# NF4 planes in 2048-column units on 32x32 TensorE tiles, weights stored turned for the feed forward, attention without plane work

### What is the reference?

```python
def block(x):
    x = x + layernorm(attention(layernorm(x)))       # 32 heads of 32, causal, alibi
    return x + layernorm(feed_forward(layernorm(x)))

def nf4_quant_dequant(w):                            # blocks of 64 along the rows of w
    flat = w.reshape(-1, 64)
    absmax = max(abs(flat), axis=1)
    idx = searchsorted(bounds, flat / absmax)        # 15 bounds, 16 codes
    return (NF4_CODE[idx] * absmax).reshape(w.shape)

def feed_forward(x):                                 # w1, w2: (2752, 1024), w3: (1024, 2752)
    gate, up = x @ dq(w1).T, x @ dq(w2).T
    return (silu(gate) * up) @ dq(w3).T
```

### What does the change do?

The weights are dequantised in 33 units of 128x2048 (22 of w1 and w2, 11 of w3), whose host layout is permuted so that the dequantised unit comes out of PSUM already turned. A plane is added up by 16 matmuls of 32x32 tiles with 512 columns, where a plane of half the size took 4 matmuls of 64x64. VectorE makes 8 planes of a unit and ScalarE 7. The block maxima now go over partitions: one maximum per column group on VectorE, 2 transposes, a small maximum and a reciprocal of 256 columns on VectorE, 4 transposes, a copy by ScalarE, and a trip through DRAM for the factor of the last multiplication. In the feed forward, stored parts of 128x1024 are split from SBUF without transposes, in 6 slots; the down products have 256 columns, not 512. Attention has its own list of events, without plane work, with scores of head m beside exp of m-1 and turns of m-2; 17 units and the planes of the next one's first pieces come ahead of it, the rest behind. The q, k, v weights are split in 24 chunks of 128 outputs, in 4 slots. The presets of ScalarE's planes move to GpSimd, and planes start only once the first layer norm is done.

```diff
-WC = 256
-WCH = D // WC
...
+WC = P
+CHUNKS = D // WC
+VC = 2 * WC
+V_CHUNKS = D // VC
 QB = 64
-NB = D // QB
-TILES12 = 2 * FT
-TILES = TILES12 + FT
+C4, T2, NN = 4, 2, 256
+KSLOTS = 4 * T2
+EIGHT = QB // (C4 * T2)
+NB = P // EIGHT
+UNITS12 = FT
+W3_SB = 2
+W3_UNITS = FT // T2
+UNITS = UNITS12 + W3_UNITS
+DC = D // NN
...
-MAKERS = ("ADA", "DAD", "ADA", "DAD", "ADA")
-PER_PIECE = len(MAKERS[0])
+MAKERS = ("DA", "DA", "DA", "DA", "DA", "DA", "DA", "D")
 PIECES = len(MAKERS)
-BATCH_ENDS = (2, 4)
+BATCHES = ((0, 1), (2, 3), (4, 5), (6, 7))
+BATCH_AFTER = (3, 5, 7, 9)
...
+CUT_UNIT = 17
+CUT = CUT_UNIT * PIECES + BATCH_AFTER[0] + 1
...
         if m < HEADS:
             add("scores", m)
             add("peak", m)
+        if m == HEADS - 1:
+            add("scores_done")
+        if 0 < g < HG and i == 3:
+            for e in ("inverse_out", "finish"):
+                add(e, g - 1)
+        if g > 0 and i == 1:
+            add("inverse", g - 1)
         if 0 < m <= HEADS:
-            turned(m - 1, (0, 1))
-        if m < HEADS:
-            add("exp", m)
-        if 0 < m <= HEADS:
-            turned(m - 1, (2,))
-        if g > 0 and i == 0:
-            add("inverse", g - 1)
-            if g + 1 < HG:
-                add("heads", g + 1)
-        if g > 0 and i == 1:
+            add("exp", m - 1)
+        if 2 <= m < HEADS + 2:
+            for x in range(3):
+                add("prob_turn", m - 2, x)
...
+    work = projections()
+    first = work.index(("ln_low", TT - 1))
+    spread(work, CUT - 1, first, len(work))
+    piece()
+    assert state["piece"] == CUT
+    events.remove(("sum", CUT_UNIT, 0))
+    events.extend(attention())
+    work = feed_forward()
+    spread(work, ALL_PIECES + 4, work.index(("out_products", 2)), work.index(("split", PARTS - 6)))
+    assert state["piece"] == ALL_PIECES + 4
     return events
...
-                                  apply_absolute_value=True).then_inc(self.top_ready, 1)
-    def inverses(self, dve, n):
-        s = n % self.RAW
+        wait(dve, self.tops_turned, n)
+        self.nc.vector.reduce_max(self.peaks[:, :], self.raw[:, s, :].rearrange("p (c n t) -> p n c t", c=C4, t=T2), AX.XY,
+                                  apply_absolute_value=True).then_inc(self.peaks_ready, 1)
...
+    def turn_peaks(self, pe, n):
...
+        for h in range(2):
+            cols = slice(h * P, (h + 1) * P)
+            op = self.nc.tensor.transpose(self.psum[:, self.TOP_BANK, cols], self.peaks[:, cols], self.ident[:, :])
+        op.then_inc(self.peaks_turned, 1)
...
+    def tops(self, dve, n):
+        dve.wait_ge(self.peaks_turned, n + 1)
+        wait(dve, self.unit_ready, n)
+        self.nc.vector.reduce_max(self.top[:, :], self.psum[:, self.TOP_BANK, 0:NN].rearrange("p (b e) -> p b e", e=EIGHT),
+                                  AX.X).then_inc(self.top_ready, 1)
         dve.wait_ge(self.top_ready, n + 1)
...
-        self.nc.vector.reciprocal(self.inv[:, s, :], self.safe[:, s, :]).then_inc(self.inv_ready, 1)
+        wait(dve, self.tops_turned, n)
+        self.nc.vector.reciprocal(self.eightfold(self.inv), self.repeated(self.safe)).then_inc(self.inv_ready, 1)
...
+    def turn_tops(self, pe, n):
+        pe.wait_ge(self.inv_ready, n + 1)
+        pe.wait_ge(self.unit_ready, n + 1)
+        for kind, of in enumerate((self.inv, self.unit_top)):
+            for h in range(2):
+                op = self.nc.tensor.transpose(self.psum[:, self.TOP_BANK, kind * NN + h * P:kind * NN + (h + 1) * P],
+                                              of[:, h * P:(h + 1) * P], self.ident[:, :])
+        op.then_inc(self.tops_turned, 1)
...
     def scale(self, pool, n):
         s = n % self.RAW
-        pool.wait_ge(self.inv_ready, n + 1)
-        blocks = self.raw[:, s, :].rearrange("p (b k) -> p b k", k=QB)
-        self.nc.gpsimd.tensor_tensor(blocks, blocks, self.inv[:, s, :].unsqueeze(2).broadcast_to([P, NB, QB]),
-                                     ALU.mult).then_inc(self.scaled, 1)
...
-                    wait(pe, self.rescaled, n)
-                for c in range(2):
-                    for r in range(2):
-                        op = self.nc.tensor.matmul(self.psum[self.half(c), self.BANK + r, :],
-                                                   self.steps[self.half(r), self.bound(*at), :],
-                                                   plane[self.half(r), c * self.COLS:(c + 1) * self.COLS],
-                                                   start=first, stop=last)
-                op.then_inc(self.summed, 1)
+    def add(self, pe, n, batch):
...
+            wait(pe, self.rescaled, n)
...
+                for r in range(P // self.TILE):
+                    rows = slice(r * self.TILE, (r + 1) * self.TILE)
+                    op = self.nc.tensor.matmul(self.psum[c * self.TILE:(c + 1) * self.TILE, self.BANK + r, :],
+                                               self.steps[rows, ORDER[b], :], plane[rows, c * CH:(c + 1) * CH],
+                                               start=b == 0, stop=b == NQ - 1)
+            op.then_inc(self.summed, 1)
     def rescale(self, dve, n):
         dve.wait_ge(self.summed, (n + 1) * NQ)
-        dve.wait_ge(self.tops_turned, 4 * (n + 1))
-        if n >= self.DQ:
-            dve.wait_ge(self.spilled[n % self.DQ], 32 * (n // self.DQ))
-        blocks = lambda a: a.rearrange("p r (b k) -> p (r b) k", k=QB)
-        top = self.top_turned[:, n % self.RAW, :, :].rearrange("p r b -> p (r b)").unsqueeze(2).broadcast_to([P, NB, QB])
-        self.nc.vector.scalar_tensor_tensor(out=blocks(self.dq[:, n % self.DQ, :, :]),
-                                            in0=blocks(self.psum[:, self.BANK:self.BANK + 2, :]), scalar=CODE_OFFSET,
-                                            in1=top, op0=ALU.add, op1=ALU.mult).then_inc(self.rescaled, 1)
...
-        SCORES, TURN_BANK, TURN_BANKS, OUT = 0, 3, 2, 5
+        SCORES_0, SCORES_1, TURN_BANKS, OUT = (0, 3), 1, (4, 6, 7), 5
         HEAD_LOADS = 16 * 8
-        TAKER = "DAA"
+        TAKER = ("DAA", "DDA")
...
-                    elif e == "turn":
-                        n = at[0]
-                        pe.wait_ge(back_in[n % BACK], 16 * (n // BACK + 1))
...
-                        turn(turn_pair(n), back[:, n % BACK, :]).then_inc(turned, 1)
...
                     elif e == "gate_up":
...
-                        if n == 0:
-                            pe.wait_ge(x2_lo, OT)
-                        wait(pe, multiplied, f - 1)
-                        accumulate(k.psum[:, GATE_UP + f % 2, w * OWN:(w + 1) * OWN],
-                                   [(a[:, n % SPLIT, t * P:(t + 1) * P], b[:, t, :]) for t in range(KT)
-                                    for a, b in three((f_hi, f_lo), (x2t_hi, x2t_lo))]).then_inc(gate_summed, 1)
...
+                        if n == 0 and part == 0:
+                            pe.wait_ge(x2_lo, 2 * OT)
+                        tiles = (0, 1) if w == 0 else (part,)
+                        of_d = (part,) if w == 0 else (0, 1)
...
+                        for t2 in tiles:
+                            f = 2 * j + t2
+                            if n % 2 == 0 and part == 0:
+                                wait(pe, multiplied, f - GATE_BANKS + 1)
+                            op = accumulate(k.psum[:, f % GATE_BANKS, w * OWN:(w + 1) * OWN],
+                                            [(a[:, (2 * n + t) % SLOTS, r * NN + t2 * P:r * NN + (t2 + 1) * P], b[:, t * 4 + r, :])
+                                             for t in of_d for r in range(4) for a, b in three((f_hi, f_lo), (x2t_hi, x2t_lo))],
+                                            first=of_d[0] == 0, last=of_d[-1] == 1)
+                        op.then_inc(gate_summed, 1)
                     elif e == "down":
-                        f, o = at
-                        n = TILES12 + f
...
-                            op = accumulate(k.psum[:, 2 * o + h, :],
-                                            [(a[:, f, o * P:(o + 1) * P], w[:, n % SPLIT, h * CH:(h + 1) * CH])
...
+                        v, part = at
+                        n = UNITS12 + v
+                        pe.wait_ge(lo_ready, 2 * n + part + 1)
+                        if v == 0 and part == 0:
...
+                        for o in range(OT):
+                            for dc, tile, slot in terms:
+                                t, r = divmod(slot, 4)
+                                for a, w in three((h_hi, h_lo), (f_hi, f_lo)):
+                                    op = nc.tensor.matmul(Y_BANK(o, dc), a[:, tile, o * P:(o + 1) * P],
+                                                          w[:, (2 * n + t) % SLOTS, r * NN:(r + 1) * NN],
+                                                          start=tile == DOWN_ENDS[dc][0] and a is h_hi and w is f_hi,
+                                                          stop=tile == DOWN_ENDS[dc][1] and a is h_lo)
```

(260 more changed lines are left out.)

614 lines of the change are left out of this document (334 added, 280 removed).

### What does the profiler show before the change?

How to read it: one execution, slowest core, us unless ns; L and a number is a source line. 1 busy time by engine, 2 the same in 40 slices (tenths; PEclk the granted TensorE clock), 3 DMA queues, 4 the chain that set the end, 5 groups by cost and what they waited for, 6 DMA issues and landing times. The chain is left out here.

```text
span 1042.5 us, 21755 instructions; the slowest of 8 cores (1035.0 to 1042.5 us)
## 1 busy us (share of the span) xinstructions
PE 887.8 (85%) x8448; PEld 662.2 (64%) x8448; DVE 781.2 (75%) x1204; ACT 787.7 (76%) x914; POOL 257.2 (25%) x364
## 2 busy tenths in 40 slices
PE   2779999999999965666776796489999999989995
PEld 2557888766666743445555463268878887856674
DVE  8777877787887884556656479789899888867744
ACT  3647887888999895666765688479898989868841
POOL 2323324322424240101101043312223223222200
PEclk9769999999999986898877898699999999989999
DMA  9524655554666659845541353365666655546441
GB/s 250 149 66 120 202 154 144 169 169 145 216 200 202 217 164 248 196 104 138 144 117 43 82 166 117 143 203 169 184 192 194 191 173 176 162 128 196 129 135 41
DMA packets 67461, 165.19 MB, mean 158 GB/s; under 512 B 7328, under 2 KB 21344, under 8 KB 67360
## 3 DMA queue, kind: packets, MB, share of 16 engines
q1 hardware_dynamic: 67360, 163.81, 54.1%
HBM read 112.93 MB, written 50.86 MB: 157 GB/s over the span
## 5 line engine op out<-in xcount | busy, mean ns | idle before, releaser
L495 ACT ACTIVATE nf_act_plane<-nf_raw,bounds 128x1024 fp8e4<-128x1024 f32 x528 | 565.8, 1143 | 87.7 <-PE psum L531 77.4
L505 DVE TENSOR_SCALAR nf_dve_plane<-nf_raw 128x1024 f16<-128x1024 f32 x462 | 324.9, 747 | 0.0
L461 POOL TENSOR_TENSOR nf_raw<-nf_raw,nf_inv 128x1024 f32<-128x1024 f32 x66 | 126.0, 1909 | 644.7 <-DVE nf_inv L455 644.7
L531 PE MATMUL psum<-nf_act_plane,steps 64*64 64x512 f16 x2112 | 212.5, 392 | 22.9 <-DVE nf_dq L546 22.9
L531 PE MATMUL psum<-nf_dve_plane,steps 64*64 64x512 f16 x1848 | 186.7, 393 | 1.0 <-DVE nf_dve_plane L505 1.0
L546 DVE SCALAR_TENSOR_TENSOR nf_dq<-psum,nf_top_turned 128x1024 f32<-128x1024 f32 x66 | 79.5, 1205 | 72.3 <-PE psum L531 69.9
L474 POOL TENSOR_SCALAR nf_top_turned<-nf_top 64x8 f32<-64x8 f32 x264 | 115.2, 436 | 32.3 <-POOL nf_raw L461 14.5
L1003 PE MATMUL psum<-ident,probs 128*128 128x128 f32 x384 | 69.7, 327 | 57.9 <-DVE probs_t L1283 44.5
L531 PEld LDWEIGHTS psum<-nf_act_plane,steps 64*64 64x64 f16 x2112 | 63.7, 110 | 80.0 <-issue 31.7
L1338 DVE TENSOR_TENSOR f_lo<-psum,f_hi 128x1024 fp32r<-128x1024 f32 x66 | 80.3, 1217 | 43.1 <-ACT f_hi L1168 43.1
L1273 DVE CUSTOM_DVE_ANT_0 probs<-psum,mask 128x512 f32<-128x512 f32 x64 | 59.3, 954 | 64.3 <-PE psum L992 64.0
(11 more groups left out here) (97 smaller groups left out, 1547.9 us busy)
## 6 DMA issues: line engine op xcount, KB each, us to landing
nf_raw<-in_w SPq DMA_DIRECT2D x66, 512.0 KB, 4.6
dq_dram<-nf_dq SPq DMA_DIRECT2D x132, 256.0 KB, 3.5
back<-dq_dram SPq DMA_DIRECT2D x66, 512.0 KB, 4.9
w_raw<-in_wqkv SPq DMA_DIRECT2D x24, 512.0 KB, 5.9
ks<-k_hi_dram SPq DMA_DIRECT2D x16, 512.0 KB
rows<-in_x SPq DMA_DIRECT2D x8, 512.0 KB, 4.1
v_dram<-v_part SPq DMA_DIRECT2D x16, 256.0 KB, 3.1
k_hi_dram<-k_hi SPq DMA_DIRECT2D x8, 512.0 KB, 3.3
```

Of the source, the lines that this page charges most:

```text
L461: self.nc.gpsimd.tensor_tensor(blocks, blocks, self.inv[:, s, :].unsqueeze(2).broadcast_to([P, NB, QB]), ALU.mult).then_inc(self.scaled, 1)
L495: self.nc.scalar.activation(signs, self.raw[:, n % self.RAW, :], ACT.Sign, bias=self.bounds[:, b:b + 1], scale=-UNTIE if b < ZERO else UNT ...
L505: self.nc.vector.tensor_scalar(self.dve_plane[:, q % self.BY_DVE, :], self.raw[:, n % self.RAW, :], BOUNDS[b], STEP_VALUE[b], ALU.is_le if ...
L531: op = self.nc.tensor.matmul(self.psum[self.half(c), self.BANK + r, :], self.steps[self.half(r), self.bound(*at), :], plane[self.half(r), ...
```

### How fast was the old version?

| | value |
|---|---|
| median of 2 runs | 1043.89 us |
| profiled execution's own time | 1044.49 us |
| its span, slowest core | 1042.5 us |
| PE busy | 887.8 us (85%) |
| DVE busy | 781.2 us (75%) |
| ACT busy | 787.7 us (76%) |
| POOL busy | 257.2 us (25%) |
| chain that ended last, share on PE | 38% |

### Faster or slower?

Change in run time: +2.9%.

The changed kernel is slower: it stands at 1.0289 of the kernel before (95% interval 1.0263 to 1.0314), some 1074 us against 1044. The median of 11 timed runs is 1076.03 us. The execution that was profiled is slower than those that the ratio goes by (1088.44 us at a mean TensorE clock of 0.81, where they have 0.87 to 0.89), so its last stage above all is somewhat too long.

What follows compares the result with a forecast made beforehand. The prediction took TensorE to bound the old kernel in its steady stages and VectorE the changed one. Projections of about 400 us, attention of 165 and last stages of about 405 summed to 970 us, between 920 and 1015.

Steps and rivals of the forecast that it cites:

- TensorE stops being the bound: Whole kernel: 495 wide planes cost half of about 213 us, or about 200 us, so TensorE falls behind VectorE.
- The way to slower that was named: TensorE's planes: small tiles overlap only four at a time, 426 us instead of 213, kernel near 1095 us; slower: 0.04.
- ScalarE's drop of about 100 us: ScalarE's planes: 231 wide ones instead of 528 narrow ones take about 100 us off its work.
- VectorE at 800 us: VectorE's work over the whole kernel: 800 us, against 781 before, and it sets the end.
- The small operations on the block maxima: VectorE's small maxima and rescales, now on 256 columns: some 10 us added.
- The planes were put at 325 to 345 us: VectorE's planes: 264 of twice the width still take 325 to 345 us, against 325 before.
- VectorE busy 89 to 92% of the last stages, 405 us for them: Stages after attention: 365 us of VectorE work at 89 to 92% busy, with the tail, about 405 us.
- Projections at 400 us and attention at 165 us: Projections: 355 us of VectorE, about 400 with start and stalls. Attention: 150 us of TensorE and 15 to fill.
- the 150 of the sum: Attention without planes: some 4.2 us of TensorE per head, so 150 us before the 15 to fill.

### Why was the prediction wrong?

The prediction was 970 us, 7% faster; the change made the kernel 2.9% slower, some 1074 us. The main cause is VectorE. With the change it sets the pace up to attention, busy 401 of 437 us, and it has 897.5 us of work in all where it had 781.2, while the time that was won was on TensorE and ScalarE, which then wait. In the last stage a second cause stands beside it, stored weights that are read back late.

- **TensorE stops being the bound: right.** A plane of 2048 columns in 16 matmuls of 32x32 tiles starts every 0.22 us at full clock, the same as one of 1024 columns in 4 matmuls of 64x64. At that clock the 495 planes are 109 us, and 990 were 213. The way to slower that was named, small tiles that overlap four at a time, did not happen. ScalarE's drop of about 100 us came as well (787.7 to 686.5 us).
- **VectorE at 800 us: the first step that failed, by 97 us.** The sum had the right instructions and wrong sizes. The small operations on the block maxima were put at 10 us more, and they took 50 more: the reciprocal alone grew from 16.7 to 57.8 us, since it costs 6.3 ns a column (353 ns on 32, 1753 ns on 256), and the new small maximum adds 14. The trace before held a warning: the reciprocal took 190 ns on 8 columns and 253 on 16, a slope of 8 ns, where a copy of 512 took 685 ns. The planes were put at 325 to 345 us and take 373.4. That was in the counts: 264 planes of 2048 columns are 14% more than 462 of 1024, and 14% on top of 324.9 is 371. With one plane of 15 moved back to ScalarE they took 331.6 us. GpSimd holds VectorE's planes up too: with its multiplication left out they took 312 us, a mean of 1.21 us and not 1.44, but the kernel before had the same collision within its 324.9 us.
- **VectorE busy 89 to 92% of the last stages, 405 us for them: the second step that failed, and the larger part of the miss.** They took 519 us in the profiled execution (502 by the median of the cores). VectorE was busy 404 of the last 510 us, not 365 of 405: 39 us more work, and 79% of the time and not 90. The 92 was read from ScalarE's column, and 89 was VectorE's best stretch: over the whole last stage before, with TensorE as the bound, it was busy 358 of 462 us, 77%. Of the 106 us in which VectorE stood idle in the changed kernel's last 510, 63 went to waits for parts that were read back late. In the changed kernel the sync engine issues the read-backs behind its wait for the unit's rescaling and behind six other transfers, so that VectorE stands still about 5 us per unit in the middle of the stage. With the read-backs first its wait for them fell from 63 to 29 us.
- **Projections at 400 us and attention at 165 us: two misses that cancel, by luck.** VectorE's work up to attention was 401 us and not 355, so that the projections took about 430. Attention took 111 us, 3.5 us a head and not 4.2 (and 32 heads of 4.2 us are 134 us, not the 150 of the sum), and TensorE waited 26 us for the first heads ahead of it, 137 in all. Together the two came to 568 us where 565 were forecast.
- **What shows the cause.** Each cut in VectorE's work made the changed kernel faster: the reciprocal on 32 columns (23 us less VectorE time) by 23 us, one plane of 15 moved to ScalarE (39 us less) by 18 us, GpSimd's multiplication left out (74 us less) by 33 us. Attention then started 18, 18 and 30 us earlier. Only the read-backs first, with no instruction taken away, gave 15 us, and attention started as before. The reciprocal, the plane and the read-backs together gave 72 us, more than their sum of 56, and ended at 0.9597 of the kernel before. So VectorE's work is the larger part, and the late read-backs hide some of it in the last stage: what VectorE saves there it waits, until they come early.
- **What stays open.** TensorE's clock was granted at 0.87 to 0.89 in the changed kernel and 0.93 before. It is low after idle time: TensorE waits 8.8 us for a rescaling up to 323.7 us, and the 512-column matmuls that follow have a spacing of 0.43 us at a granted clock of 0.52, which is the level of 1.2 GHz; at 332 us, at 2.4 GHz, they have 0.23. How much of the 30 us this is was not measured apart. In the profiled execution the four cores with a clock of 0.82 to 0.85 in the last stage took 8 us less for it than the four with 0.72 to 0.75 (medians), so it is likely the smaller part. Nor was the load of the first heads measured apart: a unit of planes put there had its spill issued behind those loads, and VectorE waited 19.7 us for it. And with the reciprocal, the plane and the read-backs all changed the last stage still took 466 us where the kernel before took 458, which no run explains.

### What carries over to other kernels?

When a change relieves the busiest engine, price every instruction of the one that comes next, each at its own shape, from rows of the same operation at two sizes: a slope per column is what a wider tile pays. Count columns and not only instructions when the split between engines moves. Compare stage by stage, as a total can be right in two stages by misses that cancel. Then look at what runs beside it (here GpSimd holds up VectorE's planes until its own instruction ends) and at the order of the queue that feeds it: a read-back placed behind a wait for newer work arrives late, however long its data has been ready. Two costs that stand one behind the other each show only in part when removed alone, so take them away together before calling either small.

### What was not expected of the hardware?

- The reciprocal on VectorE costs 6.3 ns a column: 199 ns on 8 columns, 353 on 32, 1753 on 256. A copy of 256 columns takes 438 ns. Taking it over the distinct values and copying out cost 0.79 us where taking it over repeated values cost 1.75.
- A GpSimd multiplication in SBUF of 4.65 us held up two VectorE planes from 2.36 to 6.26 us. The rescaling, which reads PSUM and one tile of SBUF, took 2.28 us beside it as well as alone.
- 16 matmuls of 32x32 tiles with 512 columns started every 0.22 us with their 16 weight loads, at full clock (0.26 us at a granted clock of 0.81). Four of 64x64 tiles took the same 0.22 us in the kernel before.
